# A new order of calls on all engines, and other PSUM banks for one FFN and two output projections

### What is the reference?

```
x = x + tanh(g_xattn[0]) * linear_attention(layernorm(x), ctx)      # 8 heads, softmax over q and over k
x = x + tanh(g_ffn[0])   * routed_ffn(layernorm(x), A, B, Wq, keys) # top 16 of 64 experts, rank 8
x = x + tanh(g_xattn[1]) * window_attention(layernorm(x), ctx)      # windows of 16, 8 heads, Wq Wk Wv Wo
x = x + tanh(g_ffn[1])   * int8_ffn(layernorm(x))                   # gate, up, SiLU, clip, down
```

### What does the change do?

All five lists get a new order behind roughly the first quarter. In the last part, all of batch 1's FFN and the first half of batch 2's now stand before `project_o(3)`; `hold_early` is gone and all `hold_clock` calls stand behind `gate_up(2, 1)`. `scale_gate(2)` goes from VectorE to GpSimd. `project_o` of batches 0 and 1 writes banks 2 and 3, the FFN of batch 2 banks 0 and 1. `load_ctx(2)`, `load_ctxT(2)` stand before `load_xT(2)` and `load_ctx(3)`, and the row constants two loads earlier.

```
+        o_bank = [2, 2, 0, 0]
+        ffn_bank = [2, 2, 0, 2]
...
             load_x(3)
-            load_ctx(3)
-            load_xT(2)
             load_ctx(2)
             load_ctxT(2)
+            load_xT(2)
+            load_ctx(3)
+            load(row_const[:, :], rows.partition_broadcast(P), rows_in)
             load_ctxT(3)
             load_xT(3)
-            load(row_const[:, :], rows.partition_broadcast(P), rows_in)
...
             def project_q(b):
-                    pe.wait_ge(sum_done[3], b)
+                    pe.wait_ge(o_done, GROUPS * b)
...
             def project_o(b):
                 pe.wait_ge(o_done, GROUPS * (b + 1))
-                halves(ps_bc[b], 0, wo, o_sb[b][:, :], proj_mm)
+                if b == 1:
+                    pe.wait_ge(uv_done[0], 1)
+                halves(ps_bc[b], o_bank[b], wo, o_sb[b][:, :], proj_mm)
...
             def turn_whole(c, which):
...
                     pe.wait_ge(gv_done[h], i + 1)
-                elif not all_banks[c]:
+                    if c == 0:
+                        pe.wait_ge(sum_done[3], 2)
+                elif c == 1:
                     pe.wait_ge(scaled_out[h], 2 * i)
...
             def hold_clock(n):
-                pe.wait_ge(sum_done[3], 3)
+                pe.wait_ge(scaled_out[0], 4)
```

More of the change, by code:

```diff
@@ L238, in turned @@
         def turned(c, which, n):
-            return ps_bc[c][:, 2 + which % 2, 0:n // 2].bitcast(BF16)
+            return ps_bc[c][:, ffn_bank[c] + which % 2, 0:n // 2].bitcast(BF16)
         def pair(name):
@@ L695, in _ @@
             exp_scores(0, 0)
+            mean(2, 1)
+            spread(2, 1)
             exp_scores(0, 1)
[L697 removed]
             exp_q(2)
             exp_k(2)
+            exp_scores(0, 2)
             copy_k(2)
+            exp_scores(0, 3)
             keep_even(0, 0)
[L702 to L705, removed]
+            norm2(1)
             keep_even(0, 1)
[L707 to L709 removed]
             keep_x1(2)
@@ L712, in _ @@
             spread(1, 2)
-            mean(3, 0)
-            spread(3, 0)
+            keep_even(0, 2)
+            keep_even(0, 3)
             copy_q(1, 0)
             copy_q(1, 1)
+            mean(3, 0)
             exp_routes(2)
+            spread(3, 0)
+            copy_zT(2)
+            exp_scores(1, 0)
             mean(0, 3)
             spread(0, 3)
-            copy_zT(2)
-            exp_scores(1, 0)
             exp_scores(1, 1)
+            norm3(0)
             exp_scores(1, 2)
-            norm3(0)
+            keep_x2(2)
+            keep_even(1, 0)
+            copy_v(2)
+            exp_k(3)
+            exp_q(3)
             exp_scores(1, 3)
[L726 to L729, removed]
+            copy_k(3)
             round_numbers(0, 0)
-            mean(2, 2)
-            copy_k(3)
-            keep_even(1, 0)
             keep_even(1, 1)
             round_numbers(0, 1)
+            mean(2, 2)
+            spread(2, 2)
+            keep_even(1, 2)
             copy_whole(0, 0)
             copy_whole(0, 1)
-            spread(2, 2)
+            norm2(2)
+            tanh_gate(0)
             keep_x1(3)
-            keep_even(1, 2)
             mean(1, 3)
@@ L743, in _ @@
             keep_even(1, 3)
-            norm2(2)
-            tanh_gate(0)
-            exp_routes(3)
+            round_numbers(0, 2)
+            copy_q(2, 0)
             mean(3, 1)
             spread(3, 1)
-            copy_zT(3)
-            copy_q(2, 0)
             copy_q(2, 1)
             norm3(1)
+            copy_whole(0, 2)
+            output_scale(0)
+            exp_scores(2, 0)
+            exp_routes(3)
+            copy_zT(3)
+            exp_scores(2, 1)
+            exp_scores(2, 2)
+            round_numbers(1, 0)
+            exp_scores(2, 3)
+            keep_even(2, 0)
+            round_numbers(1, 1)
             keep_x2(3)
@@ L755, in _ @@
             spread(2, 3)
-            exp_scores(2, 0)
-            round_numbers(0, 2)
+            keep_even(2, 1)
+            copy_v(3)
             norm2(3)
-            copy_v(3)
-            exp_scores(2, 1)
-            exp_scores(2, 2)
+            copy_whole(1, 0)
+            keep_even(2, 2)
             copy_q(3, 0)
+            keep_even(2, 3)
             copy_q(3, 1)
[L764 to L767, removed]
+            tanh_gate(1)
+            copy_whole(1, 1)
             exp_scores(3, 0)
[L769 to L781, removed]
             mean(3, 2)
             spread(3, 2)
-            keep_even(3, 2)
-            keep_even(3, 3)
+            exp_scores(3, 1)
             norm3(2)
+            exp_scores(3, 2)
+            keep_even(3, 0)
             round_numbers(1, 2)
@@ L789, in _ @@
             output_scale(1)
+            exp_scores(3, 3)
+            round_numbers(2, 0)
+            keep_even(3, 1)
+            keep_even(3, 2)
+            copy_whole(2, 0)
+            round_numbers(2, 1)
+            keep_even(3, 3)
+            copy_whole(2, 1)
+            tanh_gate(2)
             mean(3, 3)
             spread(3, 3)
-            round_numbers(2, 0)
             norm3(3)
-            round_numbers(2, 1)
-            copy_whole(2, 0)
-            copy_whole(2, 1)
+            round_numbers(2, 2)
+            copy_whole(2, 2)
+            output_scale(2)
             round_numbers(3, 0)
             copy_whole(3, 0)
-            tanh_gate(2)
             round_numbers(3, 1)
@@ L1003, in gate_up @@
                 for j in range(NCH):
-                    mm = nc.tensor.matmul(ps_bc[c][:, 2 + which, :], wholeT[h][which][:, j * P:(j + 1) * P], w[:, j, :],
+                    mm = nc.tensor.matmul(ps_bc[c][:, ffn_bank[c] + which, :], wholeT[h][which][:, j * P:(j + 1) * P], w[:, j, :],
                                           start=(j == 0), stop=(j == NCH - 1))
@@ L1008, in hold_clock @@
             def hold_clock(n):
-                pe.wait_ge(sum_done[3], 3)
+                pe.wait_ge(scaled_out[0], 4)
                 for _ in range(WARM):
[L1012 to L1018, removed]
+                    nc.tensor.matmul(half_b[:, 2, :], ident_b, win, start=True, stop=True)
             def inner_down(c, n):
@@ L1088, in _ @@
             attend(0, 0, FRONT)
+            keys_values(2)
             attend(0, 0, BACK)
-            keys_values(2)
+            out0(2)
             attend(0, 1, FRONT)
             attend(0, 1, BACK)
[L1093 to L1097, removed]
             rank_down(2, 0)
             turn_x1(2)
+            attend(0, 2, FRONT)
             rank_down(2, 1)
+            attend(0, 2, BACK)
+            rank_down(2, 2)
+            attend(0, 3, FRONT)
+            rank_down(2, 3)
+            attend(0, 3, BACK)
+            rank_down(2, 4)
+            project_q(1)
             project_o(0)
[L1102 to L1105, removed]
             rank_down(2, 5)
@@ L1111, in _ @@
             scores(1, 1, FRONT)
+            turn_z(2)
             scores(1, 1, BACK)
[L1113 to L1117, removed]
             rank_up(2, 0)
             rank_up(2, 1)
+            scores(1, 2, FRONT)
             rank_up(2, 2)
+            scores(1, 2, BACK)
             rank_up(2, 3)
             rank_up(2, 4)
+            attend(1, 0, FRONT)
             rank_up(2, 5)
             rank_up(2, 6)
+            attend(1, 0, BACK)
             rank_up(2, 7)
@@ L1127, in _ @@
             spread_max(3)
-            attend(1, 0, FRONT)
-            attend(1, 0, BACK)
+            scores(1, 3, FRONT)
+            scores(1, 3, BACK)
+            project_k(3)
             attend(1, 1, FRONT)
-            project_k(3)
             keys_values(3)
             attend(1, 1, BACK)
-            turn_whole(0, 0)
             out0(3)
             attend(1, 2, FRONT)
+            attend(1, 2, BACK)
+            turn_whole(0, 0)
             turn_whole(0, 1)
             gate_up(0, 0)
-            attend(1, 2, BACK)
+            turn_x1(3)
@@ L1140, in _ @@
+            gate_up(0, 1)
             attend(1, 3, FRONT)
+            rank_down(3, 0)
             attend(1, 3, BACK)
-            turn_x1(3)
-            rank_down(3, 0)
             rank_down(3, 1)
             rank_down(3, 2)
+            project_q(2)
+            project_o(1)
             rank_down(3, 3)
             rank_down(3, 4)
+            turn_whole(0, 2)
+            scores(2, 0, FRONT)
             rank_down(3, 5)
+            scores(2, 0, BACK)
             rank_down(3, 6)
+            scores(2, 1, FRONT)
@@ L1150, in _ @@
             rank_down(3, 7)
-            project_o(1)
-            gate_up(0, 1)
-            project_q(2)
+            scores(2, 1, BACK)
+            scores(2, 2, FRONT)
+            scores(2, 2, BACK)
+            inner_down(0, 0)
             turn_z(3)
+            inner_down(0, 1)
             rank_up(3, 0)
+            scores(2, 3, FRONT)
             rank_up(3, 1)
             rank_up(3, 2)
+            scores(2, 3, BACK)
+            attend(2, 0, FRONT)
             rank_up(3, 3)
```

(120 more changed lines are left out.)

99 lines of the change are left out of this document (29 added, 70 removed).

### Where does the old version spend its time?

How to read it: one execution, slowest core, us unless ns; L and a number is a source line. 1 busy time by engine, 2 the same in 40 slices (tenths; PEclk the granted TensorE clock), 3 DMA queues, 4 the chain that set the end, 5 groups by cost and what they waited for, 6 DMA issues and landing times.

```text
span 245.7 us, 8388 instructions; the slowest of 8 cores (241.2 to 245.7 us)
## 1 busy us (share of the span) xinstructions
PE 216.0 (88%) x3757; PEld 144.9 (59%) x3757; DVE 143.1 (58%) x285; ACT 126.6 (52%) x196; POOL 77.3 (31%) x105
## 2 busy tenths in 40 slices
PE   5497897999999969999969999899999887875963
PEld 5246775744487957687449774475887545343320
DVE  0665851450049763088775148537998785767573
ACT  2038141717658625765276553976945133786410
POOL 1000697101103351121740511344403435374023
PEclk9999999999999997999999999999999999999787
DMA  5989993999460002078000000000001001002004
GB/s 140 279 219 279 358 293 97 163 152 179 127 218 4 5 5 85 1 220 252 4 5 3 5 0 0 3 3 3 3 5 49 4 5 45 3 3 85 0 0 171
DMA packets 9299, 21.35 MB, mean 87 GB/s; under 512 B 672, under 2 KB 4896, under 8 KB 8624
## 3 DMA queue, kind: packets, MB, share of 16 engines
q1 hardware_dynamic: 8832, 17.68, 23.4%
q0 software_dynamic: 432, 3.15, 7.9%
HBM read 21.87 MB, written 2.10 MB: 98 GB/s over the span
## 4 chain that ended last, share of the span: by engine, by line
PE 70%; DVE 6%; SPq 5%; DMA 5%; issue 5%; POOL 5%; ACT 3%; DVEq 0%; ACTq 0%
PE half_a L901 10%; PE half_b L954 9%; PE half_a L918 9%; PE half_b L975 5%; SPq L299 5%; DMA agk<-in_AwT 5%; POOL colsum L394 5%; PE half_a L814 5%; PE half_b L814 4%; PE half_b L1004 4%; PE half_a L954 3%; PE half_b L918 3%; PE half_a L975 2%; PE half_a L1004 2%; PE half_a L859 2%
## 5 line engine op out<-in xcount | busy, mean ns | idle before, releaser
L954 PEld LDWEIGHTS half_b<-k_pad,q_exp 64*64 64x64 f32 x768 | 23.4, 135 | 4.7 <-issue 4.7
L954 PE MATMUL half_b<-k_pad,q_exp 64*64 64x32 f32 x768 | 24.8, 220 | 0.0
L425 POOL TENSOR_TENSOR probs<-probs,p_rs 128x512 f32<-128x512 f32 x12 | 12.4, 1048 | 38.8 <-DVE p_rs L1393 38.8
L975 PE MATMUL half_b<-pT,v_exp 32*32 32x32 f32 x1536 | 16.9, 193 | 4.6 <-issue 3.4
L975 PEld LDWEIGHTS half_b<-pT,v_exp 32*32 32x32 f32 x1536 | 15.0, 104 | 7.6 <-issue 6.5
L628 ACT ACTIVATE q_exp<-half_b,q_bias,q_scale 128x512 f32<-128x512 f32 x24 | 16.4, 791 | 2.9 <-PE half_b L814 2.9
L405 POOL TENSOR_SCALAR ve<-ssq 128x1 f32<-128x1 f32 x14 | 3.0, 217 | 47.0 <-ACT passed L558 46.7
L901 PE MATMUL half_a<-agk,norm_own 128*128 128x288 f32 x64 | 17.3, 423 | 0.0
L558 ACT ACTIVATE passed<-rows_x,nm 128x1024 f32<-128x1024 f32 x14 | 16.1, 1148 | 0.4
L1271 DVE TENSOR_REDUCE k_nmax<-ctx_in 128x1 f32<-128x1024 f32 x4 | 4.9, 1214 | 19.2 <-DMA ctx_in<-in_ctx 19.2
L918 PE MATMUL half_a<-bw,query_own 128*128 128x512 f32 x32 | 14.3, 599 | 0.7 <-ACT query_own L613 0.7
(11 more groups left out here) (237 smaller groups left out, 484.3 us busy)
## 6 DMA issues: line engine op xcount, KB each, us to landing
row_const<-in_rows SPq DMA_DIRECT2D x1, 2304.0 KB, 12.7
ctx_in<-in_ctx SPq DMA_DIRECT2D x4, 512.0 KB, 7.0
rows_x<-in_x SPq DMA_DIRECT2D x4, 512.0 KB, 13.0
agk<-in_AwT SPq DMA_DIRECT2D x1, 2048.0 KB, 12.4
bw<-in_BwT SPq DMA_DIRECT2D x1, 2048.0 KB, 20.4
out<-rows_x SPq DMA_DIRECT2D x8, 256.0 KB, 2.2
ctxT_own<-in_ctxT SPq DMA_DIRECT2D x3, 512.0 KB, 8.4
norm_own<-in_xT SPq DMA_DIRECT2D x3, 512.0 KB, 6.3
```

The lines of the kernel that those rows point to most:

```text
L425: G.tensor_tensor(w, w, scale.unsqueeze(2).broadcast_to([P, TPB, 2 * HD]), ALU.mult).then_inc(w_done, 1)
L954: mm = nc.tensor.matmul(ps[c, i * 2 * HD:(i + 1) * 2 * HD], q_exp[b][c, t, :], k_pad[b % 2][c, t * HD:(t + 2) * HD], start=False, stop=(i ...
L975: mm = nc.tensor.matmul(ps[c, i * 2 * HD:(i + 1) * 2 * HD], v_exp[b][c, t, :], pT[b][c, t, :], start=True, stop=True)
```

### How fast was the old version?

| what | before |
|---|---|
| time, median of two runs | 250.74 us |
| the profiled execution's own time | 247.53 us |
| its span, slowest core | 245.7 us |
| spans of the 8 cores | 241.2 to 245.7 us |
| PE busy | 216.0 us (88%) |
| PEld busy | 144.9 us (59%) |
| DVE busy | 143.1 us (58%) |
| ACT busy | 126.6 us (52%) |
| POOL busy | 77.3 us (31%) |

### Faster or slower?

The kernel now needs 3.3% more time.

The changed kernel takes 256.69 us (median of 11 runs) where the kernel before takes 249.01 us in the same sessions (median of 10): ratio 1.0328, 95% interval 1.0279 to 1.0378. The prediction was 247.0 us with a range of 243.0 to 251.5. The profiled execution of the changed kernel took 257.65 us, its slowest core has a span of 255.9 us. As some executions show a lower granted clock on some cores, the text also compares undisturbed cores: the mean span, over all executions, of the cores with a mean granted clock of at least 0.94.

The account below looks back on a forecast made before the run. TensorE bounds the kernel to about 212 us, then a dependent chain through VectorE, ScalarE and TensorE. Projection 1.4 us earlier plus 2.5 us off the tail, 3.9 of 250.74, gives 247.0 us, range 243.0 to 251.5.

Parts of the forecast that it names:

- The new interleaving should give back 2 us: Ahead of the last output projection: the new order recovers 2 us of TensorE's 4.6 us of idle time.
- 0.6 us more work ahead of the projection: TensorE before the last output projection: 5.0 us of products moved in, some 4.4 us of idle-time matmuls out.
- VectorE will take 5 us more ahead of the projection and fit, but closely: VectorE before the last output projection: 5 us more work fits, as it is busy 24.2 of 32 us from 180.
- the way to slower: Over 90% full VectorE delays batch 3's attention, TensorE waits: 5 us more idle, 252 us; slower by over 2% had 0.07.
- 2.5 us come off behind the projection: Tail: batch 3 no longer waits behind batch 2's gate and up scales, rounding, copying and batch 1's results; 2.5 us less.
- that may stay: Last gate and up product: 5.15 us at a fallen clock against 3.8 us may remain, as the tail still has gaps.

### Why was the prediction wrong?

The change made the kernel 3.3% slower (ratio 1.0328, 256.69 us against 249.01); 247.0 us had been forecast. "Undisturbed cores" below are those with a mean granted clock of at least 0.94, compared by their mean span; "lost time" is the part of TensorE's time up to the end of the last output projection that its products at their full-speed intervals do not explain. Point by point:

**The main cause is the new order between about 136 and 200 us.** Put alone into the kernel before, with the banks of two output projections, it made the undisturbed cores 4.8 us slower (248.8 against 244.0 us, error 0.8) of some 7 us in all; the part ahead of 136 us alone, with the new loads and the additions moved to VectorE, cost 0.3 us (244.3 against 244.0), which is within the error. With the order from about 200 us on put back, the kernel still took 1.0264 times as long as before.

What the stretch does: the kernel before mixes the scores and attention calls of batches 2 and 3, so that while one batch's weights go through VectorE, ScalarE and GpSimd, TensorE has the other's. The new order mixes batch 2's calls with the rank products of batch 3 instead, finishes batch 2 first, and the first scores of batch 3, the batch that ends last, start at 188.0 us instead of 175.5. With the two attentions apart and the rank products left early, in the old banks, the undisturbed cores took 255.4 us against 245.3, and 7.5 us of the loss were idle time of TensorE. So an attention that overlaps with nothing is dear. But with the stretch alone put in, TensorE's lost time rose by 3.9 us, of which only 1.7 are idle, and 1.2 us come from something else: going from the small tiles of scores and attention (64x64, 32x32) to full 128x128 products or back costs TensorE about 0.11 us each time, and the new order does it more often. How the 4.8 us divide among the lost overlap, these changes, and the calls of batches 0 and 1 that now stand ahead of batch 3's in VectorE's and ScalarE's lists, stays open; no run varied them one at a time.

**"The new interleaving should give back 2 us."** This is the step that failed. TensorE's lost time up to the last output projection rose by 7.5 us (26.1 to 33.6): 1.3 us more idle, 1.3 us more at half clock, and 3.8 us more where TensorE goes between small tiles and full products, 89 times instead of 58. The forecast looked at the idle pieces of the old trace and assumed that a different list fills them. It never asked when each batch's chain would start in the new list, and it took the mixing itself to be free: four matmuls of a rank product take 0.97 us in a row and 1.17 us between scores calls.

**0.6 us more work ahead of the projection.** Right in size: 4.6 us of products moved ahead (5.0 said), 3.9 us of idle-time matmuls out (4.4 said), 0.7 us net. But the projection ended at 219.2 us, where 210.4 had been said and 211.6 was the time before.

**VectorE will take 5 us more ahead of the projection and fit, but closely.** It did not quite: from 200 to 212 us it is busy 11.6 of 12 us, and the last attention call waited 2.1 us for weights that VectorE turned only behind a reduction for batch 2 and a result of batch 1. The prediction named this as the way to slower, with 252 us; it is the smaller part. Putting the whole late order back took the undisturbed cores from 252.2 to 250.2 us, 2.0 of 7.0 us, and that holds the tail's losses too.

**2.5 us come off behind the projection.** They did not. From the end of the projection to that of the last gate and up product it was 19.7 us and became 20.1, with 4.6 us of products fewer behind it; that tail is a chain of waits, and taking TensorE's work out of it did not shorten it. Moreover the new chain got links of its own: batch 2's down product at half clock (3.60 us), idle-time matmuls behind it (1.54 us), two copies of 1.0 us that TensorE waits for, and slower GpSimd steps (below). Doing both transposes of batch 3 first hid the copies and gained nothing (252.4 us against 252.2 on undisturbed cores), and the clock was low for longer.

**The clock.** The forecast let the fallen clock of the last gate and up product stand ("that may stay"), which was too mild: late in the kernel it was at half speed for 9.9 us per core where it had been 2.0 us. Three more runs of idle-time matmuls took 4.5 of these 9.9 us away and 0.7 us off the cores' time: the stretch behind the last projection got 2.2 us shorter (33.8 to 31.6), and the one from batch 3's first scores to that projection 1.2 us longer. So the clock matters in the tail, by some 2 us, but 7.6 of the 8.9 us that the mean span grew are there before the tail begins.

### What carries over to other kernels?

When several batches go through the same stages and the last one ends the kernel, ask first when the last batch's longest chain starts, and whether another batch's calls lie between its steps; moving other work ahead of it only pays if it doesn't move that start. A tail that is a chain of waits doesn't get shorter when an engine's busy time is taken out of it. In a new order, read VectorE's and ScalarE's busy time by stretch: two engines that were evenly loaded and then take turns are a sign that the chains are no longer overlapped. And count how often the new order makes TensorE change between small and large products: here 31 more changes went with 3.8 us, more than the 2 us of idle time that the mixing was to fill.

### What did the runs show that was not expected?

The order of calls changed how long GpSimd's instructions take. From the timeline of the changed kernel (start, length), core 6, behind the last projection:

```profile
224.92 0.69 DVE L1459 SCALAR_TENSOR_TENSOR xs_gate<-xs_gate 128x512 f32<-128x512 f32 x1
224.94 1.17 POOL L409 TENSOR_TENSOR rs<-ve,neg_half 128x1 f32<-128x1 f32 x1
...
226.10 0.69 DVE L1417 TENSOR_TENSOR xs_up<-inter,row_const 128x512 f32<-128x512 bf16 x1
226.19 0.66 POOL L415 TENSOR_TENSOR nb<-nm,rs 128x1 f32<-128x1 f32 x1
```

The same two steps took 0.55 and 0.19 us at this place in the kernel before, and in this kernel too wherever VectorE was not in such an operation; together they put 1.1 us into the chain between the projection and batch 3's norm. `scale_up(3)` started on GpSimd 0.04 us after VectorE's `scale_gate(3)` (1.23 us long) and took 3.18 us instead of 2.14. With the late order put back all three are at their old lengths. The Trainium skill's page "SBUF — State Buffer", section "SBUF: two separate sides", says that VectorE and GpSimd share a port pair that one instruction locks for its whole length, among others when VectorE's has two SBUF inputs; by that rule, the trace agrees: all three delays (0.62, 0.47 and 1.04 us) fall beside a VectorE operation with two inputs in SBUF, and none is longer than it.

The Trainium skill's page "PSUM — Partial Sum Buffer", section "Engine vs sequencer instructions", calls the queues of ScalarE, VectorE and GpSimd strict FIFO. The trace agrees where it hurt: at 211 to 213 us a reduction of 1.14 us for batch 2 stands in VectorE's list ahead of the turning of weights (0.70 us), and TensorE waits 2.1 us for these weights.

Idle-time matmuls work on this kernel's clock, but filling some of the gaps took away only some of the low stretches: with 14 more of them the clock was low for 5.4 us per core instead of 9.9.
